# Variances and norms of x1 by chunks, in four PSUM banks, shared by ScalarE and DVE

## What was changed

Each chunk's projection gets a PSUM bank of its own and signals for itself. The variance of chunk 1 is the accumulated square of ScalarE, with the mean taken as zero; DVE takes the statistics of chunks 0, 2 and 3. The norms multiply by the inverse deviation alone: ScalarE does chunks 1, 0 and 3, DVE chunk 2. The transposed halves, the gate's folding and the experts' outputs move to other banks. Of the eight multiplications of zeros ahead of the transposes, three stay there and one is put between the two pairs; others now add zero into a bank that holds sums.

```diff
         psA = psum("psA", [P, 2 * T])
         psC = psum("psC", [P, T])
-        psZA, psZC = psum("psZA", [P, T]), psum("psZC", [P, T])
+        psZ = psum("psZ", [P, 2 * T])
+        psZA, psZC = psZ[:, 0:T], psZ[:, T:2 * T]
...
-        ps_out = tuple(bank[:, 0:2 * DS].rearrange("p (c n) -> p c n", c=2) for bank in (psA, psZA))
-        ps_turn = psC[:, 0:HALF], psZC[:, 0:HALF]
+        ps_out = tuple(bank[:, c * T:c * T + DS] for bank in (psA, psZ) for c in range(2))
+        ps_scores = tuple(bank[:].rearrange("p (c n) -> p c n", c=2)[:, :, P:DS] for bank in (psA, psZ))
+        ps_turn = psC[:, 0:HALF], psDC[:, 0:HALF]
...
-        g_banks, u_banks = (psDF, psDO, psDC, psZA[:]), (psA[:, T:2 * T], psZC[:], psA[:, 0:T], psC[:])
+        g_banks, u_banks = (psDF, psC[:], psZC, psZA), (psDO, psDC, psA[:, 0:T], psA[:, T:2 * T])
...
+            def keep_warm_adding_zero(n):
+
+                for _ in range(n):
+                    pe.matmul(ps_out[3][:, 0:P], nothing, nothing, start=False, stop=False)
...
                 for c in (2 * i, 2 * i + 1):
-                    last = project_out_a(y_a, c, stop=(c % 2 == 1))
-                last.then_inc(out_projected, 1)
+                    project_out_a(y_a, c, stop=True).then_inc(out_projected, 1)
...
             project_y_c()
             project_y_a(0)
-            keep_warm(psC, 1)
+            keep_warm_adding_zero(1)
             project_y_a(1)
-            keep_warm(psDF, 8)
+            keep_warm(psDF, 3)
             turn_x1(0)
+            keep_warm(psDF, 1)
             turn_x1(1)
...
+            def square_x1():
+
+                act.wait_ge(out_projected, 2)
+                act.activation(squares[:, 0], ps_out[1][:, 0:P], ACT.Square, scale=P ** -0.5,
+                               accum_out=mean_var[:, 0, 2:3]).then_inc(x1_squared, 1)
...
+            def norm_x1(c):
+                act.wait_ge(x1_rstd_ready, c // 2 + 1)
+                act.activation(r[:, c], ps_out[c][:, 0:P], ACT.Copy, scale=rstd[:, c:c + 1]).then_inc(x1_ready[c], 1)
...
             split_b2()
+            square_x1()
             x1_inv_std(0)
+            norm_x1(1)
+            norm_x1(0)
             x1_inv_std(1)
+            norm_x1(3)
             high_x1(0)
             high_x1(1)
...
-            def norm_x1(i):
-                dve.wait_ge(x1_rstd_ready, i + 1)
-                for c in (2 * i, 2 * i + 1):
-                    dve.tensor_scalar(r[:, c], ps_out[i][:, c % 2, 0:P], mv[:, c, 0:1], rstd[:, c:c + 1],
-                                      ALU.subtract, ALU.mult).then_inc(x1_ready, 1)
+            def x1_var(i):
+
+                chunks = (2, 3) if i else (0,)
+                for c in chunks:
+                    dve.wait_ge(out_projected, c + 1)
+                    dve.bn_stats(stats[:, c], ps_out[c][:, 0:P]).then_inc(x1_sums_done, 1)
+                dve.wait_ge(x1_sums_done, 3 if i else 1)
+                for c in chunks:
+                    last = dve.bn_aggr(mean_var[:, i, c % 2 * 2:c % 2 * 2 + 2], stats[:, c])
+                last.then_inc(x1_var_ready, 1)
+
+            def norm_x1(c):
+                dve.wait_ge(x1_rstd_ready, c // 2 + 1)
+                dve.tensor_scalar(r[:, c], ps_out[c][:, 0:P], rstd[:, c:c + 1], None, ALU.mult).then_inc(x1_ready[c], 1)
...
-            x1_stats(0)
-            x1_mean_var(0)
-            x1_stats(1)
-            x1_mean_var(1)
-            norm_x1(0)
-            norm_x1(1)
+            x1_var(0)
+            x1_var(1)
             scale_scores(0)
+            norm_x1(2)
             scale_scores(1)
```

More of the change, by code:

```diff
@@ L110, in build @@
         r = sb("r", [P, NCH, P])
-        stats, mv, rstd = sb("stats", [P, NCH, 6]), sb("mv", [P, NCH, 2]), sb("rstd", [P, NCH])
+        stats, rstd = sb("stats", [P, NCH, 6]), sb("rstd", [P, NCH])
+        mean_var, squares = sb("mean_var", [P, 2, NCH]), sb("squares", [P, 4, P])
         x1T = sb("x1T", [P, T])
@@ L136, in build @@
         ps_halo = psDC[:, 0:6]
-        ps_carry = psZC[:, T - 1:T]
-        ps_out = tuple(bank[:, 0:2 * DS].rearrange("p (c n) -> p c n", c=2) for bank in (psA, psZA))
-        ps_turn = psC[:, 0:HALF], psZC[:, 0:HALF]
-        ps_fold_gate, ps_fold = psZC[:, 0:NE], psZC[:, NE:NE + 2 * DS].rearrange("p (t n) -> p t n", t=2)
+        ps_carry = psC[:, T - 1:T]
+        ps_out = tuple(bank[:, c * T:c * T + DS] for bank in (psA, psZ) for c in range(2))
+        ps_scores = tuple(bank[:].rearrange("p (c n) -> p c n", c=2)[:, :, P:DS] for bank in (psA, psZ))
+        ps_turn = psC[:, 0:HALF], psDC[:, 0:HALF]
+        ps_fold_gate, ps_fold = psC[:, 0:NE], psC[:, NE:NE + 2 * DS].rearrange("p (t n) -> p t n", t=2)
         ps_weights = psDF
-        ps_sum, ps_fin = (psDC[:, 0:HALF], psC[:, 0:HALF]), (psDF[:, 0:HALF], psDO[:, 0:HALF])
-        ps_c = (psZA[:], psA[:, 0:T])
+        ps_sum, ps_fin = (psZC[:, 0:HALF], psA[:, T:T + HALF]), (psDF[:, 0:HALF], psDO[:, 0:HALF])
+        ps_c = (psZA, psA[:, 0:T])
         bank_of = [0, 1, 2, 3] + [1 - k % 2 for k in range(4, NX)]
-        g_banks, u_banks = (psDF, psDO, psDC, psZA[:]), (psA[:, T:2 * T], psZC[:], psA[:, 0:T], psC[:])
+        g_banks, u_banks = (psDF, psC[:], psZC, psZA), (psDO, psDC, psA[:, 0:T], psA[:, T:2 * T])
         ps_g, ps_u = [g_banks[b] for b in bank_of], [u_banks[b] for b in bank_of]
@@ L176, in build @@
         skip_ready, decayed_z_ready, out_projected = (sem(n) for n in ("skip_ready", "decayed_z_ready", "out_projected"))
-        x1_sums_done, x1_mean_ready, x1_rstd_ready = (sem(n) for n in (
-            "x1_sums_done", "x1_mean_ready", "x1_rstd_ready"))
+        x1_sums_done, x1_var_ready, x1_rstd_ready = (sem(n) for n in (
+            "x1_sums_done", "x1_var_ready", "x1_rstd_ready"))
+        x1_squared = sem("x1_squared")
         x1_log_ready, fin_log_ready = sem("x1_log_ready"), sem("fin_log_ready")
-        x1_ready, x1_turned, x1_high, x1_copied, x1_low = (sem(n) for n in (
-            "x1_ready", "x1_turned", "x1_high", "x1_copied", "x1_low"))
+        x1_ready = [sem(f"x1_ready{c}") for c in range(NCH)]
+        x1_turned, x1_high, x1_copied, x1_low = (sem(n) for n in (
+            "x1_turned", "x1_high", "x1_copied", "x1_low"))
         scores_scaled, shifted_ready, exps_ready, routing_steps = (sem(n) for n in (
@@ L269, in project_own @@
                 pe.wait_ge(wz_loaded, 16)
-                project(psZA[:], wz_sb[:, IN_ZA], x_own).then_inc(z_projected, 1)
+                project(psZA, wz_sb[:, IN_ZA], x_own).then_inc(z_projected, 1)
                 for r in range(2):
@@ L325, in project_out_a @@
             def project_out_a(src, c, stop):
-                return pe.matmul(ps_out[c // 2][:, c % 2], src[:, c * P:(c + 1) * P], wout[:, 0], start=False, stop=stop)
+                return pe.matmul(ps_out[c], src[:, c * P:(c + 1) * P], wout[:, 0], start=False, stop=stop)
             def project_out_c(src, c, stop):
                 rows = ROWS[c // 2]
-                return pe.matmul(ps_out[c // 2][:, c % 2], src[rows, c % 2 * P:(c % 2 + 1) * P], wout[rows, 1],
+                return pe.matmul(ps_out[c], src[rows, c % 2 * P:(c % 2 + 1) * P], wout[rows, 1],
                                  start=False, stop=stop)
@@ L335, in project_input @@
                 for c in range(NCH):
-                    pe.matmul(ps_out[c // 2][:, c % 2], x_own[:, c * P:(c + 1) * P], center[:],
-                              start=(c % 2 == 0), stop=False)
+                    pe.matmul(ps_out[c], x_own[:, c * P:(c + 1) * P], center[:], start=True, stop=False)
             def project_skip():
@@ L367, in turn_x1 @@
                 for c in (2 * i, 2 * i + 1):
-                    pe.wait_ge(x1_ready, c + 1)
+                    pe.wait_ge(x1_ready[c], 1)
                     last = pe.transpose(ps_turn[i][:, c % 2 * P:(c % 2 + 1) * P], r[:, c, :], ident[:])
@@ L406, in expert_1 @@
                 if k == 2:
-                    pe.wait_ge(scores_scaled, 1)
-                if k == 3:
                     pe.wait_ge(scores_scaled, 2)
@@ L411, in expert_1 @@
                     pe.wait_ge(weights_copied, 1)
+                if k == 1:
+                    pe.wait_ge(x1_copied, 1)
                 if k > 3:
@@ L447, in _ @@
             fold_gate()
-            keep_warm(psC, 2)
+            keep_warm(psZC, 2)
             fold_out()
             project_input()
-            keep_warm(psC, 2)
+            keep_warm_adding_zero(2)
             project_skip()
-            keep_warm(psC, 1)
+            keep_warm_adding_zero(1)
             combine_totals()
-            keep_warm(psC, 4)
+            keep_warm_adding_zero(4)
             pe.wait_ge(term_ready[AF], 1)
-            keep_warm(psC, 6)
+            keep_warm_adding_zero(6)
             project_y_c()
             project_y_a(0)
-            keep_warm(psC, 1)
+            keep_warm_adding_zero(1)
             project_y_a(1)
-            keep_warm(psDF, 8)
+            keep_warm(psDF, 3)
             turn_x1(0)
```

(33 more changed lines are left out.)

## The computation

```python
def ssm(x, W_in, W_out, conv_w, conv_b, dt_w, dt_b, A, Dp):
    x_inner, z = split(einsum('bld,ed->ble', x, W_in), 2)
    x_conv = silu(depthwise_conv3(x_inner, conv_w) + conv_b)
    dt = softplus(x_conv @ dt_w.T + dt_b)
    A_exp = exp(A * dt)
    y = cumsum(x_conv * dt * A_exp, axis=1) * A_exp + x_conv * Dp
    return (y * silu(z)) @ W_out.T

def moe(xt, ...):                      # 8 experts and a shared one, two chosen
    scores = softmax(xt @ gate_w.T)
    combine = two largest scores, the other experts zero
    y = sum over experts of combine_e * ((silu(xt @ W1 + B1) * (xt @ W3 + B3)) @ W2 + B2)
    return y + (silu(xt @ sw1 + sb1) * (xt @ sw3 + sb3)) @ sw2 + sb2

x1 = layernorm(x + ssm(x))             # eps 1e-5, over 128 features
out = layernorm(x1 + moe(x1))
```

## The kernel as it stood

| | before |
|---|---|
| time, median of 3 runs | 57.25 us (57.19 to 57.39) |
| profiled execution | 57.01 us, span 55.0 us on its slowest core |
| TensorE matmul busy | 49.2 us, 90% of the span |
| DVE busy | 39.0 us, 71% |
| ScalarE busy | 34.4 us, 63% |
| GpSimd busy | 25.0 us, 45% |
| TensorE's share of the chain that ended last | 79% |

### Profiler output for the unedited kernel

How to read it: one execution, slowest core, us unless ns; L and a number is a source line. 1 busy time by engine, 2 the same in 40 slices (tenths; PEclk the granted TensorE clock), 3 DMA queues, 4 the chain that set the end, 5 groups by cost and what they waited for, 6 DMA issues and landing times.

```text
span 55.0 us, 919 instructions; the slowest of 8 cores (54.5 to 55.0 us)
## 1 busy us (share of the span) xinstructions
PE 49.2 (90%) x300; PEld 38.4 (70%) x300; DVE 39.0 (71%) x98; ACT 34.4 (63%) x60; POOL 25.0 (45%) x40
## 2 busy tenths in 40 slices
PE   4999999999999999999999999999999999995000
PEld 4994372242579999999698888887889989972000
DVE  0000569999368599989888989295999699838930
ACT  4400387989979999405489976629890887910600
POOL 6988940594000369999980000007919538000000
PEclk9999999999999999999999999999999999999995
DMA  0499798995000000000000000000000000000033
GB/s 0 80 327 229 192 266 249 304 285 212 5 0 12 0 0 0 0 6 0 0 0 0 0 0 0 0 0 6 0 0 12 0 0 0 0 0 0 0 95 95
DMA packets 1988, 3.27 MB, mean 59 GB/s; under 512 B 192, under 2 KB 1216, under 8 KB 1984
## 3 DMA queue, kind: packets, MB, share of 16 engines
q1 hardware_dynamic: 1984, 3.22, 20.7%
HBM read 2.95 MB, written 0.26 MB: 59 GB/s over the span
## 4 chain that ended last, share of the span: by engine, by line
PE 79%; DVE 11%; ACT 3%; issue 1%; DVEq 1%; ACTq 0%
PE psD L239 10%; PE psC L239 7%; PE psD L234 5%; PE psD L233 5%; PE psD L232 5%; PE psD L276 4%; DVE conv L680 3%; PE psA L242 3%; DVE conv L665 3%; PE psD L281 2%; PE psA L330 2%; PE psC L232 2%; PE psC L234 2%; PE psC L233 2%; PE psA L326 2%; PE psD L292 2%
## 5 line engine op out<-in xcount | busy, mean ns | idle before, releaser
L1043 POOL TENSOR_TENSOR h_l<-conv,h_h 128x512 fp32r<-128x512 f32 x2 | 2.6, 1307 | 8.8 <-ACT h_h L599 8.8
L239 PE MATMUL psD<-const-float32-0.0 128*128 128x128 f32 x32 | 5.7, 352 | 0.8 <-PEq L1111 0.8
L592 ACT ACTIVATE s_act<-psD,lead 128x512 f32<-128x512 f32 x8 | 5.4, 685 | 1.0 <-PE psD L234 0.5
L239 PEld LDWEIGHTS psD<-const-float32-0.0 128*128 128x128 f32 x32 | 5.4, 261 | 0.7 <-issue 0.7
L893 DVE CAST pick_r<-pick 128x1024 fp32r<-128x1024 f32 x1 | 0.8, 755 | 6.1 <-POOL pick L983 6.1
L239 PE MATMUL psC<-const-float32-0.0 128*128 128x128 f32 x32 | 4.7, 282 | 0.0
L504 ACT ACTIVATE conv<-psA,lead 128x512 f32<-128x512 f32 x2 | 1.5, 768 | 4.4 <-PE psA L242 4.4
L239 PEld LDWEIGHTS psC<-const-float32-0.0 128*128 128x128 f32 x32 | 4.0, 191 | 0.1
L1027 POOL TENSOR_TENSOR w_l<-w_raw,w_h 128x768 fp32r<-128x768 f32 x2 | 3.6, 1806 | 0.0
L1043 POOL TENSOR_TENSOR h_l<-term,h_h 128x512 fp32r<-128x512 f32 x2 | 2.6, 1300 | 1.9 <-ACT h_h L599 1.9
L1004 POOL TENSOR_TENSOR decayed_z_c<-ae,sz_c 128x256 f32<-128x256 f32 x1 | 0.7, 727 | 5.9 <-ACT ae L537 5.9
(11 more groups left out here) (230 smaller groups left out, 159.4 us busy)
## 6 DMA issues: line engine op xcount, KB each, us to landing
w_raw<-w_dram SPq DMA_DIRECT2D x3, 384.0 KB, 9.3
w_raw<-w_dram SPq DMA_DIRECT2D x1, 576.0 KB, 8.8
lead<-lead_dram SPq DMA_DIRECT2D x1, 352.0 KB, 3.7
lead<-lead_dram SPq DMA_DIRECT2D x1, 288.5 KB, 4.2
out_dram<-o_tm SPq DMA_DIRECT2D x2, 128.0 KB, 1.9
wdt_sb<-w_dt_dram SPq DMA_DIRECT2D x1, 224.0 KB, 4.9
wout_gate<-w_out_gate_dram SPq DMA_DIRECT2D x1, 132.0 KB, 5.8
wz_sb<-w_z_dram SPq DMA_DIRECT2D x1, 96.0 KB, 4.1
```

What stands on the lines that cost most here:

```text
L239: pe.matmul(dst[:, 0:P], nothing, nothing, start=True, stop=True)
L592: act.activation(s_act[:, k % 2], ps_g[k], ACT.Silu, bias=b13[:, 0, k:k + 1]).then_inc(g_silu_done, 1)
L1043: pool.tensor_tensor(h_l[:, k], h[k], h_h[:, k].bitcast(F32), ALU.subtract).then_inc(hidden_low[k], 1)
```

## Forecast, written ahead of the run

The prediction took one chain of small steps, from last output projection to first expert matmul, as the bound. Of 0.5 us gained by earlier norms 0.25 would remain and reach the end: 57.0 us, range 56.7 to 57.3.

## Measured

The kernel now needs 0.6% less time.

The changed kernel took 56.93 us (median of 22 runs, 56.78 to 57.46) against 57.33 us for the kernel before beside it. The ratio is 0.994, with a 95% interval of 0.9921 to 0.9958: faster by 0.6%, some 0.34 us.

A forecast was written before the change was run, and what follows sets the result against it.

The forecast's parts named there:

- What bounds the stage: From output projection to first expert matmul one chain of small steps binds; TensorE's warming matmuls cover the wait until 26.80.
- a release for the transposes: On TensorE before the experts: eight warming matmuls become four, and the last no longer blocks the transposes; no size given.
- The variance by ScalarE: Chunk 1's variance as a ScalarE square, 0.30 us plus about 0.15 for the accumulator: first logarithm at about 24.80, not 25.16.
- Half given back in ScalarE's queue: Norms end 0.5 us earlier, but second logarithm, exp (0.53) and chunk 3's norm (0.30) precede the high part: 0.25 gained.
- The second half keeps the same distance: Chunk 2's norm on DVE, 0.36 us from 26.50: the second half keeps its distance to the first.
- The sum: First expert matmul at about 27.33 instead of 27.58, nothing added to the expert stage, so the time falls by 0.25 us.
- The way to a slower end: TensorE, idle some 0.8 us, loses granted clock; first expert matmuls at half speed, about 58.5 us; chance of slower 0.13.

## Review

### Why the prediction was right

The main cause: in the kernel before, the first expert matmul was held by eight warming matmuls (multiplications of zeros) that TensorE ran unconditionally ahead of the transposes; only 0.17 us earlier lay the next bound, DVE's two pairs of statistics and norms, one after the other. The change shortens both. Intervals are counted from the start of DVE's last gate of the state-space result, the last step that the change does not touch. With the warming row of the change put alone into the kernel before, the first expert matmul came 3.61 us after the last gate instead of 3.78; with the old row of eight in the changed kernel it came at 3.78 and the time was that of before (ratio 0.9993); with both changed it came at 3.44. From there to the end of the experts all six kernels took 21.43 to 21.48 us, so the 0.34 us reached the end whole: 0.34 of 57.33 is the measured 0.6%.

Point by point:

- **What bounds the stage.** The prediction said that the small steps from projection to first matmul bind, and that TensorE covers the wait with warming matmuls until 26.80 us. That order was turned round: the covering row was itself the last to end, since the norm it covered was ready at 26.46. The prediction saw both numbers and listed the shorter row as a release for the transposes, but put the gain on the steps alone. Its sum held all the same, as it set the new high part against 27.05, a time that the row of zeros had set. The runs split it in halves, 0.17 for the row and 0.17 for the steps, and show that the steps alone are worth nothing.
- **The variance by ScalarE.** Expected was a first logarithm 0.36 us earlier (24.80 against 25.16, 1.00 after the gate); it came at 1.00 to 1.02 against 1.36. From the start of the square to that of the logarithm it took 0.46 us, where 0.45 had been put. Of that, 0.15 was for the accumulator, which no row of the kernel before shows: its reading took 0.20 us but overlapped the square, and the two were done in 0.38. Without the square (DVE takes chunk 1's statistics too) the logarithm came at 1.17: chunk 0's own bank and signal give 0.19, the square 0.16.
- **Half given back in ScalarE's queue.** The prediction had ScalarE's second logarithm, exponential and norm of chunk 3 delay the high part behind the earlier norms. The norms of the first pair were expected 0.5 us earlier and the high part 0.25; they came 0.45 (done 2.21 us after the gate, where it had been 2.66) and 0.33 earlier (2.92, where it had been 3.25), so less was given back. Two terms of ScalarE's queue were mis-sized, with opposite signs. A norm by ScalarE takes 0.37 us, not the 0.30 of a plain copy of the same 128x128; the square, which reads PSUM too but has a fixed scale, took 0.28. But ScalarE starts an instruction that needs nothing from the last one before that one has ended: the second logarithm began 0.51 us after the pair of norms began, though the pair took 0.63. That the two errors partly cancelled was luck. The Trainium skill ("ScalarE: Activation LUTs", section "What ACT_TABLE_LOAD costs") gives 186 ns plus 0.833 ns per element for an activation, about 93 ns for each operand with one value per partition, and about 93 ns of overlap between neighbours. By that, as an estimate, a copy would take 293 ns, the norm with its scale 386 ns, and two of them 679 ns; the traces have 0.30, 0.37 and 0.63, near for the single ones and 0.05 shorter for the pair, and the measured times decide. That the queue does give back is shown by moving one norm from ScalarE to DVE: the first expert matmul came 0.23 us earlier again and the kernel took 56.65 us.
- **The second half keeps the same distance.** The second half (chunks 2 and 3) was to come as much earlier as the first. This step failed: it gained 0.17 to 0.18 us (its high part at 3.59 to 3.61 us after the gate, before at 3.77 to 3.78), not the 0.25 forecast, nor the 0.33 of the first half. On the cores profiled its norms did end 0.33 earlier (26.98 with the gate at 23.95, 27.16 with it at 23.80), but both chunks came at once to a TensorE that had been waiting, and from their norms to the end of their transposes it took 0.54 us (26.98 to 27.52) instead of 0.39 (27.16 to 27.55). It cost nothing, but only just. The second half's transposes stand ahead of the first expert matmul in TensorE's order: the last of them began 0.37 us before that matmul in the kernel before and 0.15 us in the changed one, whose chain of waits runs through them and DVE's norm of chunk 2. In all six kernels that matmul began 0.14 us after the end of the first high part, which points to the high part as what released it. For the second half's own matmuls there was time. TensorE came to them 0.78 us after the first (28.18 and 27.40), when their high part was ready (27.56 + 0.39 = 27.95).
- **The sum.** 0.25 us was forecast, 0.34 us measured in the stage. The difference is the overlap on ScalarE, mainly: from the end of the first exponential to the high part it took 1.37 us (25.51 to 26.88), where 1.47 had been put.
- **The way to a slower end.** The danger named was that fewer warming matmuls cost granted clock, for a time of about 58.5 us, a price worked out from no row. They did not cost it, in the profile of the changed kernel: TensorE was idle for 0.65 of the 2.40 us ahead of the experts, where 0.8 had been put, and the granted clock (last but two) stayed at 1.00, the 2.4 GHz level, there and in the matmuls behind it.

```profile
25.00:27.40 2.40, 1.75 (x14) 1.34 (x13) 1.55 (x8) 2.13 (x8) 2.40 (x2) 1.00 0.00 0
27.40:30.00 2.60, 2.60 (x19) 2.41 (x18) 2.17 (x14) 2.09 (x5) 1.45 (x3) 1.00 0.01 3
```

These two rows are busy time by stretch: the stretch, its length, busy time of TensorE's matmuls, of its weight loads, of DVE, ScalarE and GpSimd, the granted clock, and the transfers' share and rate.

What stays open: no run separates the four banks from the shared norms. Together they moved the first expert matmul by 0.02 us only: 3.61 with the short row alone, 3.59 with everything but the square. The traces of these two show why: with the banks and shared norms the first logarithm came 0.19 us earlier (1.17 against 1.36), but the second 0.18 later (2.24 against 2.06), behind the two norms in ScalarE's queue. What the banks would give with all norms left on DVE was not measured.

### What to carry to other kernels

An unconditional filler on an in-order engine is a wait of fixed length: when the work it hides gets shorter, it must get shorter too, or the gain is lost whole, and when the chain of waits runs through a filler, compare its end with the time at which the covered work was ready. Where work moves to another engine, add up that engine's queue to the step that ends the stage; here one norm too many on ScalarE cost 0.23 us. On eight cores that reach a stage at different times, it is best measured on each core from the last step that the change does not touch: there 0.02 us is seen, where the intervals of the times are 0.1 to 0.2 us to either side.

### What the runs showed of the hardware

Two transposes take 0.22 to 0.23 us of the chain when they follow the zeros without a gap, as in the kernel before and with all eight put back into the changed one. In the changed kernel, where TensorE had waited for the norms, the same pair took 0.14 us of issue and 0.41 us (the ends of matmuls are modelled by the profiler). So when the old row of zeros, which ended 0.34 us after the norm that it covered (26.80 and 26.46), was shortened by itself, only 0.17 us came back. ScalarE's accumulator is read by an instruction of its own, 0.20 us, which started 0.17 us after the square, 0.11 us before its end.
